# Graph network and expert layer on one core: fewer tile numbers loaded in the edge loop's last trip, and one-hot rows built behind the low part

**Profile.** One profiled execution on the slowest core, in us unless ns is written; L12 is line 12 of the kernel. 1 busy time (PEld: TensorE's weight loads), 2 busy tenths in 40 slices (PEclk: granted clock), 3 DMA queues, 4 the chain that ended last, 5 costly groups with the idle time before them and its releaser, 6 DMA issues. The chain is left out here.

```text
span 908.9 us, 17092 instructions
## 1 busy us (share of the span) xinstructions
PE 853.1 (94%) x4164; PEld 670.7 (74%) x4165; DVE 628.5 (69%) x1716; ACT 650.0 (72%) x1444; POOL 601.6 (66%) x615
## 2 busy tenths in 40 slices
PE   9988998999999998998999999989999999999997
PEld 5446776776667676766777767668888999999996
DVE  6947887787878787777887777646884455554553
ACT  4427888898899898989999999735555555555553
POOL 2227777777777777777777777349404577776864
PEclk9998999999999999999999999979999999999999
DMA  8557877788778787887887878619852444443443
GB/s 252 170 162 226 256 242 235 238 248 246 237 236 249 236 246 232 250 241 238 242 244 235 237 240 258 155 32 271 271 155 47 64 67 78 72 77 65 79 69 49
DMA packets 90977, 169.26 MB, mean 186 GB/s; under 512 B 17608, under 2 KB 56910, under 8 KB 90840
## 3 DMA queue, kind: packets, MB, share of 16 engines
q0 software_dynamic: 43696, 122.35, 49.4%
q1 hardware_dynamic: 46232, 44.79, 16.9%
q10 hardware_dynamic: 944, 0.92, 0.3%
HBM read 146.98 MB, written 21.43 MB: 185 GB/s over the span
## 5 line engine op out<-in xcount | busy, mean ns | idle before, releaser
L984 POOL DMA_INDIRECT gath<-q_rows,idx_t x408 | 390.2, 956 | 137.3 <-issue 88.1
L1039 DVE SCALAR_TENSOR_TENSOR h_lo<-bank,h_hi 128x512 fp32r<-128x512 f32 x327 | 222.8, 686 | 85.7 <-ACT h_hi L1206 82.9
L1190 ACT ACTIVATE bank<-gath 128x512 f32<-128x512 f32 x327 | 198.3, 607 | 22.4 <-DMA gath<-q_rows,idx_t 19.9
L1206 ACT ACTIVATE h_hi<-bank 128x512 fp32r<-128x512 f32 x327 | 193.6, 597 | 25.3 <-PE agg_ps L1405 8.9
L1346 PE MATMUL bank<-p_hi,ohT 128*128 x327 | 138.4, 423 | 32.1 <-ACT bank L1190 21.4
L1404 PE MATMUL agg_ps<-h_hi,oh 128*128 128x512 f32 x408 | 162.7, 399 | 5.0 <-DVE h_lo L1039 5.0
L1405 PE MATMUL agg_ps<-h_lo,oh 128*128 128x512 f32 x408 | 162.0, 397 | 0.0
L1347 PE MATMUL bank<-p_lo,ohT 128*128 x327 | 129.3, 396 | 0.0
L1346 PEld LDWEIGHTS bank<-p_hi,ohT 128*128 128x128 f32 x327 | 61.8, 189 | 80.9 <-issue 69.6
L1967 POOL DMA_INDIRECT out<-y_out,sca_i x56 | 92.7, 1655 | 41.1 <-issue 15.7
L2071 PE MATMUL bank<-tokT,fw_now 128*128 128x128 f32 x896 | 109.3, 275 | 0.8 <-ACT tokT L2027 0.8
(11 more groups left out here) (286 smaller groups left out, 1242.8 us busy)
## 6 DMA issues: line engine op xcount, KB each, us to landing
rows_sb<-rel_blocks SPq DMA_DIRECT2D x102, 128.0 KB, 4.4
fw<-in_L_ffn_W SPq DMA_DIRECT2D x16, 512.0 KB, 5.1
gath<-q_rows,idx_t POOLq DMA_INDIRECT x408, 4.4
q_rows<-q_buf SPq DMA_DIRECT2D x25, 256.0 KB, 2.7
out<-x_all SPq DMA_DIRECT2D x28, 128.0 KB, 4.1
x_all<-in_x SPq DMA_DIRECT2D x25, 128.0 KB, 2.5
xm_rows<-xt SPq DMA_DIRECT2D x25, 128.0 KB, 3.6
x_all<-in_x SPq DMA_DIRECT2D x2, 640.0 KB, 10.1
```

Source lines behind the costliest of these rows:

```text
L984: pool.indirect_dma_start(out=gath[:, j % RING, :], out_offset=None, in_=q_rows[:, :], in_offset=bass.IndirectOffsetOnAxis(ap=idx_t[:, j:j ...
L1039: dve.scalar_tensor_tensor(out=h_lo[:, j % LO_RING, :], in0=z_of(slot0, j), scalar=0.0, in1=h_hi[:, j % HI_RING, :].bitcast(F32), op0=ALU. ...
L1190: actv.activation(z_of(slot0, j), gath[:, j % RING, :], ACT.Copy).then_inc(s_seed, 1)
L1206: actv.activation(h_hi[:, j % HI_RING, :], z_of(slot0, j), ACT.Relu).then_inc(s_hi, 1)
```

**Starting point.**

- time, median of 3 runs: 908.91 us (908.79 to 911.26)
- profiled execution: time / span: 910.95 us / 908.9 us
- busy share PE / DVE / ACT / POOL: 94% / 69% / 72% / 66%
- gathers (L984), 408: 390.2 us busy, 956 ns each
- granted TensorE clock, mean: 0.988 of full speed

**Computes.**

```python
def _L0_gnn_ref(x, W1, b1, W2, b2, nn_index, k):
    src, tgt = nn_index[0], nn_index[1]
    x_i, x_j = x[tgt], x[src]
    feat = jnp.concatenate([x_i, x_j - x_i], axis=-1)
    h = jax.nn.relu(feat @ W1 + b1)                 # hidden width 512
    msg = h @ W2 + b2
    out = jax.ops.segment_sum(msg, tgt, num_segments=num_nodes)
    deg = jax.ops.segment_sum(jnp.ones((msg.shape[0], 1)), tgt, num_segments=num_nodes)
    return out / (deg + 1e-08)

x = x + _L0_gnn_ref(_layernorm(x), ..., edge_index, 16)
x = x + _L0_ffn_ref(_layernorm(x)[None], ...)[0]    # routed experts
```

**Change tried.** ScalarE's loads in the last trip: it loads the numbers of slots 400, 404, 408 and 407, four in place of seventeen. Trips before it load five, as they did. VectorE in the first pass: the low part of every fourth slot is issued ahead of the four one-hot rows, which are issued behind it and no longer wait for `s_sum` there, and the low part's own wait for `s_sum` is left out. `passes` after the first keep the old waits.

```diff
-                def build_oh(slot0, q):
-
-                    wait_after(dve, s_sum, slot0 + (q - 3) * GROUP - 1)
+                def build_oh(slot0, q, freed_by_hi=False):
+
+                    if not freed_by_hi:
+                        wait_after(dve, s_sum, slot0 + (q - 3) * GROUP - 1)
                     local = here[0] + q * GROUP
...
                 def split_lo(slot0, j):
                     wait_after(dve, s_hi, step_no(slot0, j))
-                    wait_after(dve, s_sum, slot0 + j - LO_RING)
+                    if not isinstance(slot0, int):
+                        wait_after(dve, s_sum, slot0 + j - LO_RING)
...
+                        split_lo(0, j)
                         if j % GROUP == 3 and j // GROUP + 3 < NG:
-                            build_oh(0, j // GROUP + 3)
-                        split_lo(0, j)
+                            build_oh(0, j // GROUP + 3, freed_by_hi=True)
...
+                        left = min(UNROLL, NS - slot0)
+                        ends = range(0, left + 1, GROUP)
+                        vals = dict(zip(ends, load_tiles(mybir.EngineType.Activation, local0, len(ends), GROUP)))
                         if slot0 + UNROLL >= NS:
-                            return load_tiles(mybir.EngineType.Activation, local0, UNROLL + 1)
-                        ends = range(0, UNROLL + 1, GROUP)
-                        return dict(zip(ends, load_tiles(mybir.EngineType.Activation, local0, len(ends), GROUP)))
+                            vals[left - 1], = load_tiles(mybir.EngineType.Activation, local0 + left - 1, 1)
+                        return vals
```

**Predicted.** GpSimd's gathers were taken to pace the edge loop, and ScalarE's last loads to set its end. Loads 2.9 us plus clock 1.1 us gave 4.0 us less: 904.9 us, range 903.2 to 907.0.

**Effect.** Change in run time: -0.56%.

The kernel with the change took 905.18 us (median of 7 runs, 902.10 to 907.43), against 908.92 us before (7 runs, 908.65 to 913.48). The ratio is 0.9944, 95% interval 0.9928 to 0.9961: about 5.1 us less, between 3.5 and 6.5 us, by the ratio, and 3.7 us by the medians. The profiled execution took 907.43 us, the longest of the seven; its span is 905.3 us.

A forecast was written before the change was run, and what follows sets the result against it.

The forecast's parts named there:

- the gathers of GpSimd set the pace of the loop: Edge loop: 408 gathers start 1.26 us apart, all GpSimd's own time; VectorE's reordering makes none earlier and counts as zero.
- the loads stand on the path to the end: After the last gather: ScalarE's 3.79 us before its next high part hold the last trip's seventeen loads, while TensorE stands still.
- the final copy: End of the edge loop: copy at 597.91 us, to come 2.9 us earlier; the next stage begins after it.
- the loads give 2.9 us: Last trip: at about 0.22 us a load the four remaining take 0.9 us, so everything behind comes 2.9 us earlier.
- the clock gives a further 1.1 us: Six last sums: TensorE's shorter gap keeps its clock up at least in part, about 1.1 us more.
- The sum: Whole kernel: 2.9 us from the loads and 1.1 us from the clock reach the end, 4.0 us in all.
- The other side: Load start-ups, a fallen clock and a block change waiting elsewhere leave only 1.5 us, 907.4 us, within 0.3%; same 0.20.

**Why the prediction was right, and which term was mis-sized.**

**Main cause.** 904.9 us were forecast (903.2 to 907.0), 905.18 us measured. ScalarE's thirteen loads fewer at the end of the edge loop make the kernel faster: the pause before its last high parts shrank from 3.79 to 1.20 us, and TensorE's clock came back sooner behind it. With them changed alone it took 904.59 us against 909.05 us, ratio 0.9942 (0.9923 to 0.9961), as much as the full change with 0.9944 (0.9928 to 0.9961).

**That the gathers of GpSimd set the pace of the loop, so that VectorE's part is worth nothing: right, as far as the runs can tell.** Before and after, all 408 gathers start 1.26 us apart in the mean and the last at 578.4 and 578.3 us. With VectorE's reordering and dropped waits alone the ratio was 0.9991 (0.9974 to 1.0009), no change that could be measured. That the gathers set the pace is read from their pauses of at most 0.3 us; no run made them faster or slower.

**That the loads stand on the path to the end: right, though not by way of the final copy.** At the end of the loop nothing else covers ScalarE's pause: the last three high parts, their low parts and the last three sums wait for it one behind the other. The prediction had the next stage begin after the copy of the last sum. In the trace of before that copy ended at 598.51 us, 2.06 us ahead of the stage's first transposes. These began 0.43 us behind TensorE's own last matmuls (L1507), which it reached from the last sum without a pause:

```profile
598.94 1.20 PE L1507 MATMUL bank<-zero_r 128*128 128x512 f32 x2
...
600.57 1.94 PE L1884 MATMUL bank<-ident,agg_all 128*128 128x128 f32 x8 [0.43 <-PEq L945]
...
604.99 0.60 PE L1884 MATMUL bank<-ident,agg_all 128*128 128x128 f32 x4
```

After, the same matmuls (L1511) ended at 597.73 us and the transposes began at 598.15 us, again with 0.43 us between. So the sums and TensorE's clock set the end of the stage. From the third tile's transposes (the last row above) to the end, the traces of the two kernels and of the three runs between them all need 303.5 to 304.1 us, so what is gained before that point reaches the end.

**That the loads give 2.9 us: 2.6 us.** The prediction divided the whole pause of 3.79 us by seventeen. The instruction for seventeen values took 3.58 us and one for five 1.10 us, twelve values in 2.48 us or 0.207 us a value; a further 0.2 us of the pause is not loading. The two load instructions that remain take 0.95 us and leave a pause of 1.20 us, not 0.9 us. The Trainium skill, "Runtime: NRT & Kernel Launch", section "Instruction fetch mechanics", gives about 200 ns for each register that a load from HBM fills; here the values come from a tile on the chip, and the trace has nearly the same, 207 ns.

**That the clock gives a further 1.1 us: the wrong place, and probably too little.** The prediction let the shorter gap keep TensorE's clock up at least in part, and took its gain from the last six sums at 0.39 us in place of 0.63 us. In the trace of the full change they still took 0.63 us and more: a gap of 2.39 us was followed by the lower level, 1.2 GHz. The gain came behind the loop, where the clock returned to 2.4 GHz at about 596.4 us in place of 603.9 us, so that the first transposes and products of the next stage ran at full speed. From the first of the six sums to the third tile's transposes the kernel before needed 10.33 us, with the change 7.99 us, 2.3 us less. With the loads changed alone it was 9.17 us, 1.2 us less, of which about 0.4 us did come from the sums. The length of the slow stretch differs between executions of the same tail: with VectorE's part alone and all seventeen loads the stretch took 11.36 us, 1.0 us more than in the trace of before. That the clock is a cost by itself a run with all seventeen loads and 18 matmuls of zeros in TensorE's gap shows: the stretch took 6.79 us, and the kernel 0.9968 (0.9952 to 0.9985) of its time. The Trainium skill, "TensorE: Matmul & The Clock Gate", section "What's actually happening", has the clock at half rate unless the engine has been busy of late; the end of the loop agrees, where the sums behind a gap of 4.97 us took 0.63 us and with that gap filled 0.39 to 0.49 us. The trace has only 0.50 and 1.00 as levels that last. The last section has a fall that came while TensorE was counted as busy.

**The sum.** 4.0 us were forecast. By the ratio 5.1 us were measured, by the medians 3.7 us. That the total came so near is in part luck: the loads gave less than they were priced at, and the clock's gain came from another place, in an amount that differs between executions. In the pair of traces the tail, from the last clearing of a bank to the third tile's transposes, is 4.93 us shorter (2.59 us for the loads, 2.34 us for the clock). 1.29 us of it are missing from the span, since the profiled execution came to its last cleared bank at 590.40 us and not at 589.11 us. In the five traces that point lies between 587.30 and 590.40 us, with VectorE's new order at both ends, and the last gathers start alike (578.2 to 578.6 us); this looks like scatter between executions. The two latest are the two traces with a stretch of low clock around 570 us, and the latest has the longer one; that this is the cause is not shown.

**The other side.** The prediction's way back to within 0.3% needed two dear load calls, a lower clock and a wait for something else at the change of stage. The clock did fall, but the two calls cost 0.95 us together, and the next stage waited for TensorE's own matmuls, which the change made earlier.

**Open.** How much of the mean gain is the clock's is known only roughly: against the trace of before one trace each gives 2.3 and 1.2 us, against the one with VectorE's part alone 3.4 and 2.2 us. The ratio's 5.1 us less 2.6 us for the loads gives 2.5 us, with an interval of 0.9 to 3.9 us; the medians leave 1.1 us. No run had four loads and the rest of the gap filled as well, which would have parted the two.

**What to carry to other kernels.**

Look at the drain of a pipelined loop by itself: what is hidden while the loop runs at the pace of its slowest engine stands bare when that engine has finished, and register loads at 0.2 us each, which no busy time counts, are then worth their full length. A pause in front of TensorE is to be priced with the clock behind it, which can cost nearly as much again: in the pair of traces the shorter pause gave 2.59 us and the clock 2.34 us. In the loop itself, reordering VectorE, which sat idle for 94.8 us there before, waiting for ScalarE's high parts, moved nothing that could be measured.

**What the runs showed of the hardware that was not expected.**

A gap of 2.39 us brought TensorE's granted clock to its lower level as a gap of 4.97 us did, and when it rose again did not follow the gap alone. Counted from the start of the first sum behind the gap, it rose after about 3.0 and 7.4 us with the same four loads, and after 9.3 and 11.5 us with seventeen (from the clocks of the windows). It also fell inside the loop at the gate products of 8 and 24 columns, while TensorE was counted as busy throughout and the last gap before them was 0.74 us (0.73 us with the change). In the kernel before:

```profile
568.00:570.00 2.00, 2.00 (x19) 2.00 (x19) 2.00 (x8) 1.41 (x3) 1.39 (x3) 0.95 0.75 225
570.00:572.00 2.00, 2.00 (x6) 1.62 (x7) 0.99 (x4) 0.60 (x1) 1.58 (x2) 0.50 0.68 205
572.00:574.00 2.00, 2.00 (x8) 1.57 (x7) 0.44 (x1) 1.07 (x2) 1.51 (x2) 0.70 0.91 262
```

and with the change:

```profile
570.00:572.00 2.00, 2.00 (x7) 1.72 (x7) 0.92 (x5) 0.60 (x1) 1.39 (x3) 0.50 0.71 195
572.00:574.00 2.00, 2.00 (x6) 1.52 (x6) 0.14 (x1) 0.77 (x2) 1.70 (x2) 0.50 0.80 232
574.00:576.00 2.00, 2.00 (x7) 1.56 (x6) 0.99 (x2) 1.38 (x3) 1.39 (x3) 0.53 0.99 327
```

In the three other traces the clock stayed at 1.00 there, with the same instructions.
